# Product-key experts on one core: ranking and bounds of the next tile moved between the weighing chunks, fills interleaved anew, three PSUM banks for each kind of work

**Profiler page.** The page is one execution under the profiler, slowest core; times in us unless marked ns, Lnnn a source line. Parts: engine busy times, 40 slices in busy tenths (PEclk is TensorE's granted clock), DMA queues, the critical chain, the costliest instruction groups (busy, mean ns, idle before and its releaser), DMA issues. The chain is left out here.

```text
span 3388.4 us, 57762 instructions
## 1 busy us (share of the span) xinstructions
PE 2803.0 (83%) x23906; PEld 2353.9 (69%) x23906; DVE 2131.7 (63%) x5564; ACT 1090.7 (32%) x2036; POOL 305.7 (9%) x276
## 2 busy tenths in 40 slices
PE   5997985999679869999999999886785488885995
PEld 3885774999647658878887888786673244445995
DVE  4335565777555557787788678865575556626774
ACT  3222221666322221122112212221231145542663
POOL 0000001344100000000000000001000000001552
PEclk8997996999869979999999999998897679976998
DMA  2000002556300030000000000001000300002664
GB/s 61 1 1 16 1 1 84 196 207 214 123 13 1 1 131 2 2 2 2 2 2 1 2 2 1 2 2 52 1 1 13 115 28 30 30 4 96 211 211 156
DMA packets 59107, 171.10 MB, mean 50 GB/s; under 512 B 14171, under 2 KB 39774, under 8 KB 52446
## 3 DMA queue, kind: packets, MB, share of 16 engines
q0 software_dynamic: 15456, 110.90, 9.4%
q1 hardware_dynamic: 43390, 56.51, 5.0%
HBM read 140.91 MB, written 26.21 MB: 49 GB/s over the span
## 5 line engine op out<-in xcount | busy, mean ns | idle before, releaser
L1264 PE MATMUL ps<-ex_xT,ex_parts 128*115 128x256 f32 (+1 forms) x2760 | 356.4, 286 | 19.1 <-DVE ex_parts L1352 15.8
L1264 PEld LDWEIGHTS ps<-ex_xT,ex_parts 128*115 128x115 f32 (+1 forms) x2760 | 338.9, 185 | 23.8 <-issue 19.6
L1522 PE MATMUL ps<-pk_valueT,pk_hot 128*64 128x32 f32 x8192 | 307.4, 263 | 11.0 <-ACT pk_valueT L1605 11.0
L1522 PEld LDWEIGHTS ps<-pk_valueT,pk_hot 128*64 128x64 f32 x8192 | 305.0, 154 | 14.0 <-ACT pk_valueT L1605 14.0
L1591 ACT ACTIVATE pk_hidden<-ps 128x512 f32<-128x512 f32 x128 | 76.4, 597 | 689.9 <-PE ps L1495 689.9
L1495 PE MATMUL ps<-pk_xT,pk_down 128*128 128x128 f32 x2048 | 248.7, 279 | 6.6 <-ACT pk_valueT L1605 6.6
L2195 DVE TENSOR_REDUCE ah_partial<-ps 128x8 f32<-128x1024 f32 (+2 forms) x192 | 178.4, 955 | 115.6 <-PE ps L2069 113.5
L1495 PEld LDWEIGHTS ps<-pk_xT,pk_down 128*128 128x128 f32 x2048 | 238.2, 193 | 14.0 <-ACT pk_valueT L1605 12.6
L1705 DVE TENSOR_TENSOR pk_hidden<-pk_hidden,ps 128x512 f32<-128x512 f32 x128 | 88.1, 688 | 250.4 <-PE ps L1522 250.4
L1532 PE MATMUL ps<-pk_up,pk_hidden 128*128 128x256 f32 x1024 | 225.3, 381 | 12.7 <-DVE pk_hidden L1705 12.7
L392 PE MATMUL ps<-xa_values_w,xa_probsT 128*128 128x256 f32 x960 | 226.1, 392 | 3.2 <-ACT xa_probsT L441 3.2
(11 more groups left out here) (337 smaller groups left out, 4569.5 us busy)
## 6 DMA issues: line engine op xcount, KB each, us to landing
ex_results<-result SPq DMA_DIRECT2D x32, 256.0 KB, 2.9
q_parts<-ph_qkT SPq DMA_DIRECT2D x12, 512.0 KB, 4.1
ah_q<-q_parts SPq DMA_DIRECT2D x32, 192.0 KB
normal<-rt_rows SPq DMA_DIRECT2D x2, 2048.0 KB, 7.6
pk_down<-in_L_ffn_down SPq DMA_DIRECT2D x1, 4096.0 KB, 18.4
pk_up<-in_L_ffn_up SPq DMA_DIRECT2D x1, 4096.0 KB
ah_k<-k_parts SPq DMA_DIRECT2D x16, 192.0 KB
g_x<-in_x SPq DMA_DIRECT2D x1, 2048.0 KB
```

Of the source, the lines that this page charges most:

```text
L1264: last = nc.tensor.matmul(ps[0:R, bank, j * SLOTS:(j + 1) * SLOTS], parts[:, b % 2, left, w:w + R], xT[:, b % 2, right, k, :], start=(k + ...
L1522: last = nc.tensor.matmul(ps[half * KEYS:(half + 1) * KEYS, W + n % WBUF, i * HALF:(i + 1) * HALF], hot[:, n % RING, i, :], valueT[:, half ...
```

**Old kernel.**

| what | value |
|---|---|
| time, median of 3 runs | 3370.19 us (3363.88 to 3384.74) |
| profiled execution: its own time, its span | 3390.26 us, 3388.4 us |
| PE busy over the span | 2803.0 us (83%) |
| DVE busy over the span | 2131.7 us (63%) |
| ACT busy over the span | 1090.7 us (32%) |
| one steady tile of this stage | 67.20 us, of which PE busy 61.51, DVE busy 51.31, ACT busy 15.35 |

**Reference program.**

```python
inv = jax.lax.rsqrt(jnp.mean(x * x, axis=-1, keepdims=True) + EPS)
x_norm = x * inv * norm_w
q = (x_norm @ wq).reshape(B, T, HEADS, 2, DIM_KEY)
sim = jnp.einsum('bthpd,hkpd->pbthk', q, keys)
s1, i1 = jax.lax.top_k(sim[0], K)
s2, i2 = jax.lax.top_k(sim[1], K)
all_idx = (i1[..., :, None] * NUM_KEYS + i2[..., None, :]).reshape(B, T, HEADS, K * K)
all_scores = (s1[..., :, None] + s2[..., None, :]).reshape(B, T, HEADS, K * K)
final_scores, pk = jax.lax.top_k(all_scores, K)
final_idx = jnp.take_along_axis(all_idx, pk, axis=-1)
wd = expert_down[final_idx]
wu = expert_up[final_idx]
hidden = jnp.einsum('btd,bthkd->bthk', x_norm, wd)
hidden = jax.nn.gelu(hidden, approximate=False)
hidden = hidden * jax.nn.relu(final_scores)
out = jnp.einsum('bthk,bthkd->btd', hidden, wu)
```

**Patch.** The order of VectorE's work, the order of the fills on TensorE and ScalarE, and the use of the PSUM banks change; every operation and its size stay as they were. VectorE now ranks tile 0 and finds its bounds ahead of the loop. In the loop it writes the values and the first one-hot rows of a tile, adds the finished tile before to the stream, and takes the first ranks of the next tile ahead of the first weighing; the other ranks and the places follow after the weighings of chunks 1, 2 and 4, the bounds after the last. TensorE turns the next tile's row after the first hidden fill, not after the fourth; the similarities of the next tile follow after two hidden fills, not four, and the other six are spread over the value fills, one after every second. The fills rotate through three banks, not two, and the chunks through three, not four.

```diff
--- before.py
+++ after.py
@@ -1435,8 +1435,8 @@
             hot_ready, weight_ready, weighted, y_ready, tile_done = (st.sem(n) for n in (
                 "row_ready", "xT_psum_ready", "xT_ready", "filled", "emptied", "number_ready", "numberT_psum_ready",
                 "numberT_ready", "value_ready", "hot_ready", "weight_ready", "weighted", "y_ready", "tile_done"))
-        W, WORK, XT, Y = 0, 4, 6, 7
-        WBUF = 4
+        W, WORK, XT, Y = 0, 3, 6, 7
+        WBUF, WORKBUF = 3, 3
         NUMBER = D
         block = st.block()
 
@@ -1452,13 +1452,13 @@
 
         def tile_fills(t):
 
-            fills = [("hidden", t, k) for k in range(HID_FILLS // 2)]
+            fills = [("hidden", t, 0), ("hidden", t, 1)]
             if t < TILES - 1:
                 fills += [("sims", t + 1, j) for j in range(SIM_FILLS)]
             for k in range(VT_FILLS):
                 fills.append(("value", t, k))
-                if k % 4 == 1:
-                    fills.append(("hidden", t, HID_FILLS // 2 + k // 4))
+                if k % 2 == 1 and 2 + k // 2 < HID_FILLS:
+                    fills.append(("hidden", t, 2 + k // 2))
             return fills
 
         order = [("sims", 0, j) for j in range(SIM_FILLS)]
@@ -1475,9 +1475,9 @@
                 last.then_inc(xT_psum_ready, 1)
 
             def free_bank(fill):
-                if fill >= 2:
-                    pe.wait_ge(emptied, fill - 1)
-                return WORK + fill % 2
+                if fill >= WORKBUF:
+                    pe.wait_ge(emptied, fill - WORKBUF + 1)
+                return WORK + fill % WORKBUF
 
             def similarities(t):
                 pe.wait_ge(xT_ready, t + 1)
@@ -1546,12 +1546,13 @@
                 for kind, _, k in tile_fills(t):
                     if kind == "hidden":
                         hidden_units(t, k)
+                        if k == 0 and t < TILES - 1:
+                            turn_x(t + 1)
                     elif kind == "value":
                         if k == 0:
                             turn_number(t)
                         turn_values(t, k)
                     elif k == 0:
-                        turn_x(t + 1)
                         similarities(t + 1)
                 weights(t)
                 if t == 0:
@@ -1581,14 +1582,14 @@
                     fill = number_of["sims", t, j]
                     act.wait_ge(filled, fill + 1)
                     nc.scalar.activation(sims[:, t % 2, j * 8:(j + 1) * 8, :].rearrange("p s k -> p (s k)"),
-                                         ps[:, WORK + fill % 2, :], ACT.Copy).then_inc(emptied, 1)
+                                         ps[:, WORK + fill % WORKBUF, :], ACT.Copy).then_inc(emptied, 1)
 
             def hidden_units(t, k):
                 fill = number_of["hidden", t, k]
                 if t and k == 0:
                     act.wait_ge(y_ready, t)
                 act.wait_ge(filled, fill + 1)
-                nc.scalar.activation(hidden[:, 4 * k:4 * k + 4, :].rearrange("p j n -> p (j n)"), ps[:, WORK + fill % 2, :],
+                nc.scalar.activation(hidden[:, 4 * k:4 * k + 4, :].rearrange("p j n -> p (j n)"), ps[:, WORK + fill % WORKBUF, :],
                                      ACT.Gelu).then_inc(emptied, 1)
 
             def turned_number(t):
@@ -1602,7 +1603,7 @@
                 act.wait_ge(filled, fill + 1)
                 if t and k == 0:
                     act.wait_ge(weight_ready, CHUNKS * t)
-                nc.scalar.activation(valueT[:, 4 * k:4 * k + 4, :].rearrange("p j n -> p (j n)"), ps[:, WORK + fill % 2, :], ACT.Copy)\
+                nc.scalar.activation(valueT[:, 4 * k:4 * k + 4, :].rearrange("p j n -> p (j n)"), ps[:, WORK + fill % WORKBUF, :], ACT.Copy)\
                     .then_inc(emptied, 1)
 
             act.wait_ge(gain_loaded, 16)
@@ -1612,12 +1613,13 @@
                 for kind, _, k in tile_fills(t):
                     if kind == "hidden":
                         hidden_units(t, k)
+                        if k == 0 and t < TILES - 1:
+                            turned_x(t + 1)
                     elif kind == "value":
                         if k == 0:
                             turned_number(t)
                         turned_values(t, k)
                     elif k == 0:
-                        turned_x(t + 1)
                         similarities(t + 1)
 
         @block.vector
@@ -1631,7 +1633,7 @@
                 nc.vector.tensor_scalar(row[:], tile_of(g.x, t), agg[:, t, 0:1], scale[:, t:t + 1], ALU.subtract, ALU.mult)\
                     .then_inc(row_ready, 1)
 
-            def ranks(t):
+            def first_ranks(t):
 
                 dve.wait_ge(emptied, number_of["sims", t, SIM_FILLS - 1] + 1)
                 for k in range(SIDES):
@@ -1640,11 +1642,20 @@
                 for k in range(SIDES):
                     last = nc.vector.match_replace(rest[:, k, :], best[:, k, 0:8], sims[:, t % 2, k, :], MASKED)
                 s.link(last)
+
+            def second_ranks(t):
+
                 for k in range(SIDES):
                     last = nc.vector.max(best[:, k, 8:16], rest[:, k, :])
+                s.link(last)
+
+            def first_places(t):
+
                 for h in range(HEADS):
                     nc.vector.max_index(index[:, h, 0:8], best[:, 2 * h, 0:8], sims[:, t % 2, 2 * h, :])
-                s.link(last)
+
+            def second_places(t):
+
                 for h in range(HEADS):
                     last = nc.vector.max_index(index[:, h, 8:16], best[:, 2 * h, 8:16], rest[:, 2 * h, :])
                 s.link(last)
@@ -1730,21 +1741,35 @@
                 dve.wait_ge(sim_psum_ready, c + 1)
                 nc.vector.tensor_copy(sim_w[:, c, :], ps[:, W + 2 * c:W + 2 * c + 2, :].rearrange("p b n -> p (b n)")).then_inc(sim_ready, 1)
             dve.wait_ge(iota_loaded, 16)
+            first_ranks(0)
+            second_ranks(0)
+            first_places(0)
+            second_places(0)
+            bounds(0)
             for t in range(TILES):
-                if t < TILES - 1:
+                more = t < TILES - 1
+                if more:
                     take_row(t + 1)
-                ranks(t)
-                bounds(t)
-                if t:
-                    leave(t - 1)
                 for half in range(2):
                     values(t, half)
                 for k in range(RING):
                     hot_rows(CHUNKS * t + k)
+                if t:
+                    leave(t - 1)
+                if more:
+                    first_ranks(t + 1)
                 for k in range(CHUNKS):
                     weigh(CHUNKS * t + k)
                     if k + RING < CHUNKS:
                         hot_rows(CHUNKS * t + k + RING)
+                    if more and k == 1:
+                        second_ranks(t + 1)
+                    if more and k == 2:
+                        first_places(t + 1)
+                    if more and k == 4:
+                        second_places(t + 1)
+                if more:
+                    bounds(t + 1)
             leave(TILES - 1)
 
 
```

**Predicted.** It took TensorE to be close to the limit, with removable waits. From 3370 us it took 66 us for 14 tiles and 4 us for the last, and added 2 us for the first: 3302 us, between 3285 and 3330.

**Outcome.** New time over old: 0.968, so faster.

The changed kernel takes 3262.89 us (median of four runs, 3257.12 to 3269.63) against 3367.45 us for the kernel before, whose median here has a fourth run; the ratio is 0.968, with a 95% interval of 0.964 to 0.972. It is faster by about 105 us, where 68 us were forecast.

The account below looks back on a forecast made before the run.

Parts of the forecast that it names:

- The cause: TensorE in this stage: busy 61.51 of a 67.2 us steady tile; the change removes waits but takes nothing off any engine.
- what is left: Steady tile: about 1.5 us of TensorE's waits remains, around the projection and the last emptying.
- The size per tile: Steady tile: about 62.5 us instead of 67.2; 14 times 4.7 is 66 us.
- The brackets: TensorE's waits in a steady tile: 0.98, 0.49, 0.89 and eight times 0.25 us go, in sum 4.4 us.
- the term for the tails: Pipeline tails at each short wait of TensorE, counted as busy, may give up to 1 us more a tile.
- The ends of the stage: Last tile gains some 4 us more, with no next tile to rank; first tile gives about 2 us back.
- VectorE's pieces fit between the chunks: Between chunks: pieces of about 2.1, 1.6 and 1.8 us just fit, with three one-hot buffers and banks, without holding TensorE.
- The slower outcome: Each tile's chunks: late ranks stop TensorE about 6 us, giving about 3395 us; slower by over 1% had chance 0.03.
- The values were ready: Value fills: with ranks moved ahead of and between the weighings, values are ready long before TensorE reaches them.

**Why the prediction fell short of the gain.**

**The cause was right.** The prediction said that TensorE was nearly the limit of this stage and that the change takes its waits away without taking away any work. The measured kernel is faster by about 105 us because TensorE's tile became shorter, from 67.24 to 60.44 us, while the number of its matmuls stayed the same (780 in a tile). In a steady tile its idle time fell from 5.7 to 1.55 us; what is left is the wait ahead of the projection (0.80 us) and the one for the last fill (0.76 us), as forecast.

**The size per tile was too small: this is the step that failed.** The prediction added up the waits that the timeline shows in brackets (the idle time ahead of an entry), 4.4 us, allowed up to 1 us for pipeline tails that are counted as busy, and took 4.7 us in its sum. Measured were 6.8 us. The brackets were right to 0.3 us: 4.1 us of idle went. But PE's busy time fell as well, from 61.51 to 58.95 us with the same 780 matmuls, and this 2.6 us had been part of the same waits. So the term for the tails, up to 1 us and about 0.3 us in the sum, was the one mis-sized.

The 2.6 us lie on both sides of a wait. Ahead of it, the last matmul shows its full time to the end (an end that the profile models, while starts are recorded), and in a stream the next one starts within it: four transposes behind which TensorE waited stood as 0.60 us busy, and in an unbroken stream four take 0.45 us from start to start. Behind it, the first fill is slower: four transposes took 0.55 us until the next fill started, not 0.45. With only the third bank for the fills taken out of the changed kernel, a group of two value fills and a hidden fill took 3.22 instead of 2.74 us, though the profile showed an idle of 0.25 us. A short wait thus cost about twice its bracket. Eleven waits of the tile are gone; 0.15 us ahead of each and up to 0.10 us behind it make at most 2.8 us, near the 2.6 us that went. Why the start behind a wait is slower no run here shows. For the part ahead of the wait the Trainium skill has a reason, in "TensorE: Matmul & The Clock Gate", section "Step-by-step: what each phase is for": the drain of one matmul overlaps the fill of the next when they come back to back, and an isolated one can't hide it. The trace agrees, with 0.60 us to the end where nothing follows and 0.45 us from start to start in a stream.

The trace of the kernel before held the right price. The waits of TensorE's weight loads (PEld) that the change removes add up to 6.7 us in its steady tile, where those of the matmul queue at the same places add up to 4.3. In the tiles of 67.20 us before and 60.50 us after, the idle of the weight loads fell from 11.9 to 5.5 us, by nearly what the tile gained; that of the matmuls fell by 4.1 us.

**The ends of the stage were mis-sized too.** The sum took 14 tiles at 4.7 us and gave the last tile only the 4 us that it gains beyond them; the last tile's own 4.7 us were left out. It gained 10.1 us: before it had an idle of 5.07 us ahead of its values, behind which the granted clock was 0.64 over 4.3 us and cost about 1 us more, and the other 4 us are waits for ScalarE, as in every tile. The runs bear this split out: with VectorE's new order alone the last tile gained 6.2 us, and with the third bank alone taken out of the changed kernel it took 60.74 instead of 56.75 us. The start of the stage, for which 2 us of loss were forecast since two hidden fills move behind its wait for values, gained 1.6 us; the forecast had not counted there the waits for ScalarE between the fills, which go as well. From its first value fill to its projection the first tile took 42.2 us before and 40.9 us after. In all: 2.1 us in 14 tiles is 29 us, 6 us in the last tile and 3.6 us at the start, which is the 39 us between the forecast gain of 68 us and the stage's 106.9 us. The tile alone moves the forecast of 3302 us to 3273 us, past the lower end of its range (3285 us); the two ends alone move it to 3292 us.

**That VectorE's pieces fit between the chunks was right.** VectorE lost most of its waits between the chunks and came late at five of the eight, but TensorE's 512 products of a tile took 19.2 us in every tile after, and 18.8 to 19.5 us before. The slower outcome that the prediction named, TensorE standing still for some 6 us in the chunks, did not happen. The values were ready 5.8 and 6.3 us before TensorE came to their halves, as forecast.

**What the forecast did not say: neither half works alone.** Before the change two chains of nearly the same length bound a tile: TensorE's own, with its waits for ScalarE, and VectorE's from the last weighing through ranks, bounds and values. The waits for VectorE (0.49 and 0.89 us) were short only because TensorE was slow to arrive: with three banks and the early turn alone they became 1.73 and 2.80 us. With VectorE's new order alone the tile is 65.52 us, a gain of 1.7 us. With three banks and the early turn alone it is 66.2 us, a gain of 1.0 us (65.3 us in the six of 14 tiles in which the clock did not fall), and with the new order of the fills on top it is 68.3 us, a loss of 1.1 us. All together gain 6.8 us. Within the changed kernel the third bank is worth 4.0 us a tile (3325.94 us without it), the early turn of the row 1.3 us (3277.98 us), and the new order of the fills nothing (60.49 us a tile without it, against 60.44). VectorE's new order is worth 5.7 us there: with the fills in their old order in both, the tile is 66.21 us without it and 60.49 us with it.

**What to carry to other kernels.**

Price a wait of TensorE from start to start against an unbroken stretch of the same work, or by the wait of its weight loads at the same place, not by the idle time in the brackets of its matmuls: for waits of a quarter of a microsecond behind short groups the bracket here held half the cost. When a change frees one engine's chain, look how long the next chain is; two changes that each give 1 to 2 us a tile gave 6.8 us together, and one of them, with the new order of the fills, even cost time by itself. Work moved behind a wait, as the hidden fills were, is harmless only once that wait is gone.

**What the runs showed of the hardware.**

An idle of 5.30 us put TensorE at the lower level of its clock (granted 0.52 over the next 5 us, 1.2 GHz of 2.4), which cost 2.3 us on top of the wait; this came back in every steady tile of the run with VectorE's old order and the new order of the fills. So the long wait cost some 40% more than it lasted. With the old order of the fills too, idles of 2.8 us were followed by a granted clock of 1.00 in six of 14 tiles and of 0.50 to 0.59 in eight, in one execution of one program. In "TensorE: Matmul & The Clock Gate", section "Why this matters for your kernels", the Trainium skill advises against idle gaps between bursts of matmuls because the clock falls; the idles of 5.30 us bear that out in all 14 tiles, those of 2.8 us in eight.
